# Two banks skipped in the side-bank table behind the output projection of a fused cross-attention kernel

### What is the reference?

```python
q = layernorm(x, ln_q_g, ln_q_b) @ Wq * 64 ** -0.5      # x: 4 x 256 x 256, 16 heads of 64
k, v = split(media @ Wkv)                               # media: 4 x 1601 x 128
sim = where(mask, q @ k.T, neg_inf)
out = softmax(sim) @ v
x = x + tanh(attn_gate) * (out @ Wo)
x = x + tanh(ff_gate) * (gelu(layernorm(x, ...) @ W1) @ W2)
# then the second block: scores against media, softmax, gate, rmsnorm
```

### What does the change do?

While the table of side banks is made, the running number goes up by two ahead of item ("G", 6), which stands in phase 9 right behind the output projection ("O", 0). No instruction that computes is added or taken out.

```diff
--- before.py
+++ after.py
@@ -121,6 +121,8 @@
         for item in BODY:
             if item[0] == "M":
                 n += n % 2
+            if item == ("G", PAIRS - 2):
+                n += 2
             if item[0] in USES_BANK:
                 table[item] = n % ABANKS
                 n += 2 if item[0] == "M" else 1
```

### What does the profiler show before the change?

How to read it: one execution, slowest core, us unless ns; L and a number is a source line. 1 busy time by engine, 2 the same in 40 slices (tenths; PEclk the granted TensorE clock), 3 DMA queues, 4 the chain that set the end, 5 groups by cost and what they waited for, 6 DMA issues and landing times.

```text
span 896.1 us, 18162 instructions
## 1 busy us (share of the span) xinstructions
PE 841.9 (94%) x7751; PEld 704.2 (79%) x7751; DVE 598.1 (67%) x968; ACT 458.3 (51%) x719; POOL 397.8 (44%) x180
## 2 busy tenths in 40 slices
PE   3789999999999999999999999999999999998984
PEld 2478888788888788888788888888878778887773
DVE  6565788876766889678488886765788712125474
ACT  3355565556545556576255565744556541225351
POOL 2144556555555555556355565662566660000000
PEclk9699999999999999999999999999999999999998
DMA  8000001000000010000000000000000700000201
GB/s 278 20 2 1 1 1 39 1 2 1 1 1 1 1 38 2 1 1 1 2 1 1 1 1 2 1 2 1 1 2 1 210 1 1 1 1 1 74 13 35
DMA packets 19983, 16.80 MB, mean 19 GB/s; under 512 B 944, under 2 KB 18880, under 8 KB 19904
## 3 DMA queue, kind: packets, MB, share of 16 engines
q1 hardware_dynamic: 19616, 15.38, 5.8%
q10 hardware_dynamic: 288, 0.27, 0.1%
HBM read 14.59 MB, written 1.05 MB: 17 GB/s over the span
## 4 chain that ended last, share of the span: by engine, by line
PE 78%; DVE 13%; ACT 5%; issue 2%; POOL 1%; DMA 1%; POOLq 0%; DVEq 0%
PE psum L1237 21%; PE psum L1251 16%; PE psum L339 14%; PE psum L1206 6%; PE psum L1164 3%; PE psum L1266 3%; PE psum L1018 3%; PE psum L1032 3%; PE psum L1105 3%; DVE mx L870 2%; DVE k_lo L859 2%; DVE ot L900 1%; PE psum L1257 1%; POOL acc L436 1%; ACT k_hi L586 1%
## 5 line engine op out<-in xcount | busy, mean ns | idle before, releaser
L436 POOL TENSOR_TENSOR acc<-acc,ring 128x1024 f32<-128x1024 f32 x128 | 306.7, 2396 | 18.7 <-POOL acc L436 0.5
L870 DVE TENSOR_REDUCE mx<-psum 128x2 f32<-128x800 f32 (+2 forms) x256 | 245.6, 990 | 90.7 <-PE psum L1206 82.9
L607 ACT ACTIVATE ring<-psum 128x1024 f32<-128x1024 f32 x192 | 196.9, 1027 | 67.7 <-PE psum L1237 61.4
L431 POOL TENSOR_TENSOR acc<-ring 128x1024 f32<-128x1024 f32 x32 | 76.6, 2394 | 287.1 <-ACT ring L607 287.1
L1251 PE MATMUL psum<-ring,v 128*64 128x256 f32 (+1 forms) x1664 | 186.7, 381 | 1.7
L1251 PEld LDWEIGHTS psum<-ring,v 128*64 128x64 f32 (+1 forms) x1664 | 117.0, 137 | 60.8 <-DVE k_lo L859 3.8
L1237 PE MATMUL psum<-nm,maskrow 64*128 64x256 f32 (+1 forms) x832 | 124.5, 295 | 0.6 <-ACT ring L607 0.6
L1237 PE MATMUL psum<-q_hi,k_hi 64*128 64x256 f32 (+1 forms) x832 | 117.6, 278 | 0.0
L1237 PE MATMUL psum<-q_lo,k_hi 64*128 64x256 f32 (+1 forms) x832 | 117.4, 277 | 0.0
L1237 PE MATMUL psum<-q_hi,k_lo 64*128 64x256 f32 (+1 forms) x832 | 117.3, 277 | 0.0
L601 ACT COPY od<-psum 128x512 f32<-128x512 f32 x32 | 18.8, 587 | 172.3 <-PE psum L1257 172.3
(11 more groups left out here) (148 smaller groups left out, 1361.9 us busy)
## 6 DMA issues: line engine op xcount, KB each, us to landing
nat<-in_ctx_dram SPq DMA_DIRECT2D x8, 768.0 KB
w<-in_L_xattn_W_dram SPq DMA_DIRECT2D x2, 1024.0 KB, 8.4
ring<-in_L_xattn_Wkv_dram SPq DMA_DIRECT2D x2, 512.0 KB, 10.1
wq<-in_L_xattn_Wq_dram SPq DMA_DIRECT2D x1, 1024.0 KB, 10.3
wo<-in_L_xattn_Wo_dram SPq DMA_DIRECT2D x1, 1024.0 KB, 11.2
out_dram<-t_res SPq DMA_DIRECT2D x8, 128.0 KB, 1.8
mask<-in_mask_BxS_bk_dram SPq DMA_DIRECT2D x4, 200.1 KB, 6.8
xs<-in_x_dram SPq DMA_DIRECT2D x3, 256.0 KB, 6.6
```

The source lines that it names most:

```text
L431: nc.gpsimd.tensor_tensor(acc[:, :, :, :], ring[:, 0, :, :, :], ring[:, 1, :, :, :], ALU.add)\
L436: nc.gpsimd.tensor_tensor(acc[:, :, :, :], acc[:, :, :, :], ring[:, g, :, :, :], ALU.add)\
L607: nc.scalar.activation(ring[:, g, :, :, :], score_set[m % 2].rearrange("p (h i q) -> p h i q", h=2, i=2), ACT.Exp).then_inc(S["p_ready"], 1)
L870: nc.vector.tensor_reduce(mx[:, t, :, c], pair[:, :, 0:min(c1, KEYS) - c0], axis=AX.X, op=ALU.max).then_inc(S["m_max"], 1)
```

### What were the times without the change?

| what | value |
|---|---|
| median of 3 runs | 896.3 us (894.41 to 897.77) |
| profiled execution, its time | 897.97 us |
| profiled execution, its span | 896.1 us |
| TensorE matmul (PE) busy | 841.9 us, 94% |
| VectorE (DVE), ScalarE (ACT), GpSimd (POOL) busy | 67%, 51%, 44% |
| share of the chain that ended last | PE 78%, DVE 13%, ACT 5% |
| waits of TensorE's maximum steps (L1206) released by the copy to `od` (L601) | 2.1 us in 3 places, longest 0.7 |
| mean granted TensorE clock | 0.984 of full |

### What was predicted before the run?

The prediction took TensorE, busy 94% of the span, to bound the kernel where the change acts. Its terms, -3.0 us at the seams and +0.7 us at G.6, gave -2.3 us: 896.3 to 894.0 us, range 891.8 to 896.8.

### Did it help?

The kernel needs nearly the same time, 0.24% less.

The changed kernel took 894.89 us (median of 22 runs, 892.18 to 896.49) beside 896.56 us for the kernel before (22 runs, 894.41 to 898.74). The ratio is 0.9976 with a 95% interval of 0.9967 to 0.9986, so it is faster by 0.24%, about 2.2 us. The profiled span fell from 896.1 to 893.4 us.

The account below looks back on a forecast made before the run.

Parts of the forecast that it names:

- the wait for the copy to `od` at four ends: At four seams between lists and bodies, M.3.0 no longer waits for ScalarE's copy: 0.76 us each, together 3.0 us gained.
- The new wait in the first list: In the first list, G.6 now follows M.10.7 and waits for its reduction, some 0.7 us lost, once.
- No wait of the keys for the sum behind the projection: In a body, K.11.0 starts 0.4 us after H ends, so it does not wait: no cost.
- the way to the slower side: K.11.0 waits for H in three bodies and the seams give back nothing: 898 us; no chance of its own given.
- A small step that missed: At the seam from first list to first body, the same 0.76 us gain as at the other three.
- the other half of the way to the slower side: At the seams, later maximum steps wait for VectorE anyway, so nothing is given back; no chance of its own given.

### Why was the prediction right?

It said 894.0 us, from 891.8 to 896.8, and a gain of 0.26%. Measured were 894.89 us and a gain of 0.24%.

- **The main cause: the wait for the copy to `od` at four ends.** The four ends are those from the first list to the first body, from body to body (twice), and from the last body to the last list. Before the change, the weighted values and denominators that close a batch's list lay in a PSUM bank that the next maximum step needed at once, so TensorE stood still until ScalarE's copy of 0.58 us was done. The prediction took the difference between such an end (1.29 us from denominators to maximum step) and a place inside a body where the banks lie apart (0.53 us), 0.76 us, four times, and held that a gap closed on TensorE shortens the end by its length. In the changed kernel all four ends have 0.53 to 0.54 us. The stretches over them, from the denominators of one pair to those of the next, became 0.51, 0.78, 0.76 and 0.86 us shorter, together 2.9 us of the forecast 3.0 us. With the table skipping one bank, so that neighbours behind the output projection change but the last products and the maximum step still share a bank, the interval was 1.33 us again (1.45 us at the first end) and the kernel took 896.77 us, ratio 1.0001 (0.9986 to 1.0017). Behind the projection nothing was won in the changed kernel either: the stretch there took 27.64 us before and 27.65 us after. Together that shows that the parting of these two items makes the gain.
- **The new wait in the first list.** The prediction said that the query projection G.6, where no output projection lies ahead of it, must now wait for one more of VectorE's reductions, 0.7 us, once. It measured 0.73 us (from 0.32 to 1.05 us behind the start of the reduction), and its stretch grew from 20.74 to 21.47 us. With the skip put one item later, so that G.6 kept its bank, this wait was gone (0.33 us).
- **No wait of the keys for the sum behind the projection.** The first keys behind the output projection now take its bank, which VectorE's sum H has to read out first. The prediction read a margin of 0.4 us from the trace before, and it held: in the changed kernel H ended at 260.28 and the keys started at 260.71, and this stretch kept its length (27.64 us before, 27.65 us after). This was one half of the way to the slower side that the prediction named, and it didn't come.
- **A small step that missed.** The prediction priced all four ends alike. The first, from the first list to the first body, gave 0.51 us and not 0.76 us, although the maximum step there came 0.81 us sooner behind the denominators (1.34 and 0.53 us). There VectorE also waits for ScalarE's tanh of the gates, which stands behind the copy to `od`; so the first reduction still started 0.90 us after its maximum step, and the third maximum step waited 0.37 us for its bank. With that wait moved to the first use of the gates, the end gave 0.80 us. In the sum this is 0.3 us. It is the other half of the way to the slower side, that later maximum steps wait for VectorE anyway, and it came true at one end of four. The other three ends (2.4 us and not 2.3 us) made up for a part of it; that is luck, as about 0.1 us at the last of them is not the wait's: with the collision still there and one bank skipped it took 22.40 us beside 22.49 us before.

The net of the stretches is 2.91 - 0.73 = 2.2 us beside 2.3 us forecast and about 2.2 us timed (0.24% of 896.56 us, interval 1.3 to 3.0 us). A gain of this size lies within the spread of single runs (894.41 to 898.74 us for the kernel before) and shows only in many of them.

The Trainium skill, "Perfetto Trace Analysis", section "Matmuls", says that independent groups of matmuls should rotate through different PSUM banks so that reading one out overlaps with the next group. The trace agrees for this place: with the banks apart the copy of 0.59 us ran beside the maximum step (copy from 271.69, step from 271.57). The trace before the change also shows that rotation alone isn't enough: the table rotated there, too, and what counted was which item came back to which bank, and how soon.

### What carries over to other kernels?

In a ring of buffers that is closed over a loop's end, list the former tenant of each item's buffer across the end as well, in the first and last pass too, and price each by the interval between the two items in a place without the collision. A shift of the ring moves the collisions as much as it removes them: here the shift ahead of one item gained 0.24%, and the same shift one item later lost 0.22% (897.84 us, ratio 1.0022, interval 1.001 to 1.0033), because it put the query projection and the next values, with one item of keys between them, in one bank, so that the values waited for VectorE to read the projection out (worth 1.24 to 1.28 us, four times). After a wait is taken away, look at what else the other engines wait for at that spot, as it may become the last wait there.

### What did the runs show that was not expected?

The view of the waits understated the cost. Before the change it put 2.1 us in 3 places to the copy, but the four stretches gave 2.9 us. The fourth end stood under "issue", time for which the profile shows no releaser, though the step there starts 0.11 us after the copy's end (97.46 + 0.58 = 98.04):

```profile
97.46 0.58 ACT L601 COPY od<-psum 128x512 f32<-128x512 f32 x1 [5.80 <-PE psum L1257]
...
98.15 0.45 PE L1206 MATMUL psum<-k_hi,q_hi 64*128 64x402 f32 x2 [0.73 <-issue]
```

With one bank skipped instead of two, all four waits for the copy stood under "issue" (3.0 of the 4.3 us in this row of TensorE's waits; the fifth, of 1.2 us, stands in every kernel). There the step starts 0.09 to 0.22 us after the copy's end; at the three ends that the profile before puts to the copy it is 0.05 to 0.06 us.

```profile
PE psum L1208 <- issue: 4.3, 5, 1.2
```

And the idle time ahead of a row is less than what the wait costs: at the end of the first body it was 0.68 us before the change, while the interval to the denominators fell by 0.76 us. Unhindered, the maximum step starts 0.07 us before the denominators' last matmul ends (271.57 and 271.04 + 0.60 = 271.64). The ends of matmuls are modelled, so the 0.07 us is rough, but the two numbers add up to the 0.76 us within 0.01 us: the wait gave up that overlap as well.

Most of the spread of single runs goes with the mean granted clock of TensorE. Of the changed kernel, four runs at 0.988 took 892.3 us on the mean and eight at 0.985 took 895.5 us. That is 3.1 us, more than the gain. Why the clock differs from run to run is not shown. Kernels this close are best compared in many runs or at like clocks.
